# A graph kernel's setup: each partition loads 80 keys for a tile instead of whole rows of keys

## What was changed

A fold tile's edge is compared with the 80 keys in front of it and no longer with its whole tile and the one before. Partition p loads the 80 keys that end in front of its own edge: one transfer for each stream, in which every tile and partition is a piece of 320 bytes. A load holds up to eight rounds (five before), is compared by one instruction over all of its tiles and reduced by a second, and its rounds become ready together. A new check, `count_reach`, counts equal dst more than 80 edges apart; it has its own load on SyncE's queue. A copy of `prior` to PSUM goes. Order and form of the indirect writes stay.

```diff
+FOLD_LOAD = 8
+REACH = 80
+REACH_FROM = 36864
+REACH_ROW = 808
...
+    fold_in = [kinds[0][0][:, kinds[0][1]:kinds[0][1] + STREAMS * FOLD_LOAD * REACH].rearrange("p (t e) -> p t e", e=REACH) for kinds in row_at]
...
+    ROUNDS_OF_LOAD = [LOAD_ROUNDS[near] if c < SUM_CHUNKS else FOLD_LOAD for c, (n, near) in enumerate(CHUNKS)]
...
-        LOADED[n] = (16 if c >= SUM_CHUNKS else 32) + (LOADED[n - 2] if n >= 2 else 0)
+        LOADED[n] = (16 * STREAMS if c >= SUM_CHUNKS else 32) + (LOADED[n - 2] if n >= 2 else 0)
...
+        sp.dma_start(reach_i, bass.AP(dst.tensor, dst.offset + REACH_FROM - REACH, [[REACH_ROW, P], [1, REACH_ROW + REACH]])).then_inc(reach_loaded, 16)
-        sp.wait_ge(rows_loaded[0], 16)
+        sp.wait_ge(rows_loaded[0], LOADED[0])
...
+            if c >= SUM_CHUNKS:
+                for s in range(STREAMS):
+                    at = (CHUNK_AT[c] + s * size + i) * P - REACH
+                    act.dma_start(fold_in[n % 2][:, s * m:(s + 1) * m, :], bass.AP(key_rows.tensor, key_rows.offset + at, [[1, P], [P, m], [1, REACH]])).then_inc(rows_loaded[n % 2], 16)
+                return
...
-        v.tensor_copy(prior_ps, prior[:, :])
...
+        def count_reach():
+            dve.wait_ge(reach_loaded, 16)
+            link(v.tensor_copy(reach_f, reach_i))
+            link(v.tensor_tensor(reach_at[:, 0:REACH_ROW], reach_f[:, REACH:REACH + REACH_ROW], reach_f[:, 0:REACH_ROW], ALU.is_equal))
+            link(v.tensor_reduce(bad[:, 7:8], reach_at[:, 0:REACH_ROW], AX, ALU.add))
...
-                e = slice(at * P, (at + 2) * P)
-                for s, t in enumerate(round_tiles(rnd)):
-                    last = v.scalar_tensor_tensor(junk[:, s, 0:2 * P], keys[:, s, e], key[:, t:t + 1], prior_ps, ALU.is_equal, ALU.mult, accum_out=same_before[:, t - SUM_TILES:t - SUM_TILES + 1])
-                last.then_inc(rows_done, 1)
-                dve.wait_ge(rows_done, rnd + 1)
-                m = LOADS[load][2]
-                if at == m - 1:
+                if at == 0:
+                    m = LOADS[load][2]
...
+                    v.tensor_tensor(by_key(fold_same), by_key(fold_in[load % 2]), of_load(key, 0).unsqueeze(3).broadcast_to([P, STREAMS, m, REACH]), ALU.is_equal).then_inc(rows_done, m)
+                    dve.wait_ge(rows_done, rnd + m)
+                    fold(v.tensor_reduce(of_load(same_before, SUM_TILES), by_key(fold_same), AX, ALU.max))
...
+                    dve.sem_inc(adds_ready, 1)
```

More of the change, by code:

```diff
@@ L1177, in fast @@
     e_bias = sb("e_bias", [P, 8, D])
-    bad = sb("bad", [P, 8])
+    bad = sb("bad", [P, 9])
     bad_all = sb("bad_all", [1, 4])
@@ L1226, in fast @@
     junk = carve(STREAMS, 5 * P)
+    fold_same = junk.rearrange("p s e -> p (s e)")[:, 0:STREAMS * FOLD_LOAD * REACH].rearrange("p (t e) -> p t e", e=REACH)
     hot_lo = carve(2, HB, P)
+    reach_at = hot_lo.rearrange("p a t c -> p (a t c)")
+    reach_i = reach_at[:, 0:REACH_ROW + REACH].bitcast(I32)
+    reach_f = reach_at[:, REACH_ROW + REACH:2 * (REACH_ROW + REACH)]
+    assert REACH_FROM <= SUM_TILES * P - REACH and REACH_FROM + P * REACH_ROW >= DENSE_TILES * P and 2 * (REACH_ROW + REACH) <= 2 * HB * P
     hot_hi = carve(2, HB, NB + SPAN)
@@ L1234, in fast @@
     nth_tile = carve(FOLD_TILES)
-    fold_keep = carve(STREAMS, LOAD_ROUNDS[1], dt=I32)
-    fold_else = carve(STREAMS, LOAD_ROUNDS[1], dt=I32)
+    fold_keep = carve(STREAMS * FOLD_LOAD, dt=I32)
+    fold_else = carve(STREAMS * FOLD_LOAD, dt=I32)
     spill_top = carve(8)
@@ L1258, in fast @@
     row_at = [(u_sb, 0), (arena, 0)], [(x_sb, 0), (arena, STREAMS * ROW)]
+    assert STREAMS * FOLD_LOAD * REACH <= STREAMS * ROW
+    fold_in = [kinds[0][0][:, kinds[0][1]:kinds[0][1] + STREAMS * FOLD_LOAD * REACH].rearrange("p (t e) -> p t e", e=REACH) for kinds in row_at]
     row_in = [[z[:, at:at + STREAMS * ROW].rearrange("p (s e) -> p s e", s=STREAMS) for z, at in kinds] for kinds in row_at]
@@ L1346, in fast @@
     assert LN_BLOCKS % 2 == 0 and 2 * D == P and KVQ_STORES[-1][1] == LN_PAIRS
-    pads_set, consts, nat_loaded, w_loaded = sem("pads_set"), sem("consts"), sem("nat_loaded"), sem("w_loaded")
+    zeros_set, consts, nat_loaded, w_loaded = sem("zeros_set"), sem("consts"), sem("nat_loaded"), sem("w_loaded")
     nat_floats, nat_turned, nat_copied = sem("nat_floats"), sem("nat_turned"), sem("nat_copied")
-    bad_counted, bad_summed, pre, blank_set = sem("bad_counted"), sem("bad_summed"), sem("pre"), sem("blank_set")
+    bad_counted, bad_summed, pre = sem("bad_counted"), sem("bad_summed"), sem("pre")
     CLEARED = [((COLS, GROUP),)] + [((0, GROUP // 2), (GROUP // 2, GROUP))] * (GROUPS - 2) + [TOP_PIECES]
@@ L1368, in fast @@
     checks_made = sem("checks_made")
+    reach_loaded = sem("reach_loaded")
     key_stored = sem("key_stored")
@@ L1578, in fast @@
     LOADS = [(CHUNK_ORDER[0], sum(FIRST_LOADS[:z]), m) for z, m in enumerate(FIRST_LOADS)]
-    LOADS += [(c, i, min(LOAD_ROUNDS[CHUNKS[c][1]], CHUNKS[c][0] - i)) for c in CHUNK_ORDER[1:] for i in range(0, CHUNKS[c][0], LOAD_ROUNDS[CHUNKS[c][1]])]
+    ROUNDS_OF_LOAD = [LOAD_ROUNDS[near] if c < SUM_CHUNKS else FOLD_LOAD for c, (n, near) in enumerate(CHUNKS)]
+    LOADS += [(c, i, min(ROUNDS_OF_LOAD[c], CHUNKS[c][0] - i)) for c in CHUNK_ORDER[1:] for i in range(0, CHUNKS[c][0], ROUNDS_OF_LOAD[c])]
     assert sum(FIRST_LOADS) == CHUNKS[CHUNK_ORDER[0]][0]
@@ L1622, in setup_sp @@
     def setup_sp(sp):
-        sp.wait_ge(pads_set, 1)
+        sp.wait_ge(zeros_set, 1)
         for a, nat in ((dst, dst_nat), (src, src_nat), (edge_weight, w_nat)):
@@ L1628, in setup_sp @@
             sp.dma_start(nat[QF - FULL:QF - FULL + 1, QB - 1, 0:REST], a[QF * GE:E].rearrange("(p i) -> p i", p=1)).then_inc(done, 16)
-        sp.wait_ge(blank_set, 1)
+        sp.wait_ge(zeros_set, 2)
         sp.dma_start(dense_v[0:1, :], blank[0:1, :]).then_inc(dense_cleared[GROUPS - 1][-1], 16)
         clear(sp, GROUPS - 1, *TOP_PIECES[-1]).then_inc(dense_cleared[GROUPS - 1][-1], 16)
-        sp.wait_ge(rows_loaded[0], 16)
+        sp.dma_start(reach_i, bass.AP(dst.tensor, dst.offset + REACH_FROM - REACH, [[REACH_ROW, P], [1, REACH_ROW + REACH]])).then_inc(reach_loaded, 16)
+        sp.wait_ge(rows_loaded[0], LOADED[0])
         for h in range(len(TOP_PIECES) - 2, -1, -1):
@@ L1820, in load_rows @@
             size, near = CHUNKS[c]
+            if c >= SUM_CHUNKS:
[3 more added lines that the diff above has]
+                return
             at = (CHUNK_AT[c] + i - near) * P
-            for a, of in enumerate((key_rows,) if c >= SUM_CHUNKS else (key_rows, edge_weight)):
+            for a, of in enumerate((key_rows, edge_weight)):
                 rows = of[at:at + size * STREAMS * P].rearrange("(s e) -> s e", s=STREAMS)[:, 0:(m + 2 * near) * P]
@@ L1971, in setup_dve @@
             v.memset(nat[:, QB - 1, :], 0)
-        v.memset(w_nat[:, QB - 1, :], 0.0).then_inc(pads_set, 1)
-        v.memset(blank[:, :], 0.0).then_inc(blank_set, 1)
+        v.memset(w_nat[:, QB - 1, :], 0.0).then_inc(zeros_set, 1)
+        v.memset(blank[:, :], 0.0).then_inc(zeros_set, 1)
         dve.wait_ge(nat_loaded, 16 * 6)
@@ L1999, in setup_dve @@
         iota_ps = banks[:, 7, 0:P]
-        prior_ps = banks[:, 7, P:3 * P]
         v.tensor_copy(iota_ps, iota_f[:, :])
-        v.tensor_copy(prior_ps, prior[:, :])
         v.tensor_copy(dst_i, dst_f)
@@ L2038, in count_outside @@
         def count_outside():
-            v.memset(bad[:, :], 0.0)
+            v.memset(bad[:, 0:7], 0.0)
             link(v.tensor_tensor(rel[:, :], dst_f, base, ALU.subtract))
@@ L2092, in count_negative @@
             link(v.tensor_reduce(bad[:, 5:6], src_f, AX, ALU.add))
-            link(v.tensor_reduce(bad[:, 7:8], bad[:, 0:7], AX, ALU.add))
+            link(v.tensor_reduce(bad[:, 8:9], bad[:, 0:8], AX, ALU.add))
             dve.sem_inc(bad_counted, 1)
@@ L2205, in of_load @@
                     def of_load(z, first):
                         cols = z[:, CHUNK_AT[c] - first:CHUNK_AT[c] - first + size * STREAMS]
-                        return cols.rearrange("p (s i) -> p s i", s=STREAMS)[:, :, i + 1 - m:i + 1]
-                    v.tensor_scalar(fold_keep[:, :, 0:m], of_load(same_before, SUM_TILES), 0.0, -1.0, ALU.is_gt, ALU.add)
-                    fold(v.scalar_tensor_tensor(fold_else[:, :, 0:m], of_load(same_before, SUM_TILES), 0.0, of_load(trash, SUM_TILES), ALU.is_gt, ALU.mult))
@@ L2210, in setup_dve, with in_load, by_key @@
-                    fold(v.tensor_tensor(of_load(add_idx, 0), of_load(dense_idx, 0), fold_keep[:, :, 0:m], ALU.bitwise_and))
-                    fold(v.tensor_tensor(of_load(add_idx, 0), of_load(add_idx, 0), fold_else[:, :, 0:m], ALU.bitwise_or))
+                        return cols.rearrange("p (s i) -> p s i", s=STREAMS)[:, :, i:i + m]
+                    def in_load(z):
+                        return z[:, 0:STREAMS * m].rearrange("p (s i) -> p s i", s=STREAMS)
+                    def by_key(z):
```

(14 more changed lines are left out.)

## The computation

```python
def step(h, _):                                    # x 10, N = 12500 nodes, 200000 edges, 64 features
    agg = segment_sum(h[s] * wn[:, None], d, num_segments=n)
    return ((1.0 - ALPHA) * agg + ALPHA * feat_0, None)
...
src, dst = src[argsort(dst)], dst[argsort(dst)]    # inputs: the edges come sorted by dst
x = layernorm(x + L0(x, edge_weight, src, dst))    # the ten steps above
x = layernorm(x + L1(x, edge_attr, ...))           # one attention layer over the same edges
```

## The kernel as it stood

| | |
|---|---|
| median of 3 runs | 9453.57 us |
| the profiled execution, its span | 9451.7 us |
| setup: first and last dense write start | 43.5 us, 1438.3 us |
| GpSimd busy, whole span | 6980.4 us (74%) |
| VectorE busy, 200 to 400 us and 1200 to 1400 us | 190.5 us, 46.0 us |
| DMA, 0 to 600 us and 600 to 1000 us | 334 to 383 GB/s, 183 to 207 GB/s |

### Profiler output for the unedited kernel

The page is one execution under the profiler, slowest core; times in us unless marked ns, Lnnn a source line. Parts: engine busy times, 40 slices in busy tenths (PEclk is TensorE's granted clock), DMA queues, the critical chain, the costliest instruction groups (busy, mean ns, idle before and its releaser), DMA issues.

```text
span 9451.7 us, 147025 instructions
## 1 busy us (share of the span) xinstructions
PE 7974.5 (84%) x50439; PEld 4253.4 (45%) x50439; DVE 4550.7 (48%) x13997; ACT 5553.7 (59%) x7291; POOL 6980.4 (74%) x7533
## 2 busy tenths in 40 slices
PE   3877728999999999999999999999999766666666
PEld 3776613333333333333333333333333456666665
DVE  8999823333333333333333333333333555566666
ACT  2444306888888888888788888888888311111111
POOL 6777766777777777777777777777777577777776
PEclk5555559999999999999999999999999677677776
DMA  9993428999999999999999999999999555555554
GB/s 360 362 346 127 158 34 289 358 341 349 347 339 345 333 352 347 338 344 336 342 346 333 349 335 350 345 338 345 335 346 341 146 146 144 146 145 144 146 143 122
DMA packets 1397635, 2644.38 MB, mean 280 GB/s; under 512 B 684234, under 2 KB 723181, under 8 KB 1396624
## 3 DMA queue, kind: packets, MB, share of 16 engines
q1 hardware_dynamic: 989328, 2214.41, 65.7%
q0 software_dynamic: 233888, 257.77, 10.5%
q10 hardware_dynamic: 173664, 162.70, 5.4%
HBM read 2401.68 MB, written 232.39 MB: 279 GB/s over the span
## 4 chain that ended last, share of the span: by engine, by line
POOL 49%; PE 21%; issue 17%; DVE 9%; DMA 4%; ACT 1%; SPq 0%; DVEq 0%; POOLq 0%; ACTq 0%
POOL arena L1791 32%; PE banks L2636 16%; POOL arena L1807 16%; DVE arena L2128 4%; DVE arena L2199 2%; POOL dense L1760 2%; PE banks L2594 2%; DMA arena<-node_rows,src_idx 2%; PE banks L2698 1%; ACT arena L1842 1%; DVE arena L2218 1%; DMA dense<-arena 1%; PE banks L2691 1%; DMA x_sb<-key_rows 0%; PE banks L2736 0%
## 5 line engine op out<-in xcount | busy, mean ns | idle before, releaser
L1862 ACT ACTIVATE arena<-arena 128x1024 f32<-128x1024 f32 x4900 | 4760.9, 1044 | 1302.1 <-DMA arena<-dense 1252.8
L1791 POOL DMA_INDIRECT arena<-node_rows,src_idx x4528 | 4273.4, 944 | 1401.5 <-issue 1369.6
L2636 PE MATMUL banks<-arena,u_sb 128*64 128x512 f32 x11760 | 2606.7, 594 | 199.5 <-ACT arena L1862 199.4
L2636 PE MATMUL banks<-arena 128*64 128x512 f32 x12000 | 2658.9, 593 | 0.0
L1807 POOL DMA_INDIRECT arena<-kv_rows,src_idx x1563 | 1482.4, 948 | 544.8 <-issue 476.0
L2636 PEld LDWEIGHTS banks<-arena,u_sb 128*64 128x64 f32 x11760 | 859.6, 137 | 1626.1 <-issue 1537.9
L2636 PEld LDWEIGHTS banks<-arena 128*64 128x64 f32 x12000 | 884.0, 137 | 1446.8 <-issue 1369.8
L1760 POOL DMA_INDIRECT dense<-arena x1028 | 1009.5, 982 | 397.5 <-issue 322.4
L2340 DVE TENSOR_SCALAR arena<-banks,step_rel,w_tab 128x64 f32<-128x64 f32 x4538 | 1214.4, 337 | 116.5 <-DVE arena L2351 87.8
L2412 DVE MEMSET arena<- 128x128 f32 x510 | 83.9, 165 | 2003.9 <-PE banks L2691 1999.9
L1944 ACT ACTIVATE banks<-arena 128x64 f32<-128x64 f32 x196 | 44.6, 228 | 1670.8 <-DVEq L2496 1663.8
(11 more groups left out here) (301 smaller groups left out, 5321.4 us busy)
## 6 DMA issues: line engine op xcount, KB each, us to landing
arena<-dense SPq DMA_DIRECT2D x3490, 512.0 KB
dense<-blank SPq DMA_DIRECT2D x8, 13056.0 KB, 109.6
arena<-in_dst_dram SPq DMA_DIRECT2D x195, 512.0 KB
arena<-node_rows,src_idx POOLq DMA_INDIRECT x4528
dense<-blank SPq DMA_DIRECT2D x1, 50000.0 KB, 218.2
arena<-in_edge_attr_dram SPq DMA_DIRECT2D x195, 256.0 KB
x_sb<-key_rows ACTq DMA_DIRECT2D x27, 1792.0 KB
u_sb<-key_rows ACTq DMA_DIRECT2D x22, 1792.0 KB
```

The lines of the kernel that those rows point to most:

```text
L1791: gp.indirect_dma_start(out=rows_in[:, n % ROWS, s, :], out_offset=None, in_=rows, in_offset=bass.IndirectOffsetOnAxis(ap=idx.bitcast(U32) ...
L1862: nc.scalar.activation(planes[:, q % PLANES, half, :], ring[:, n % SLOTS, :], ACT.Relu, scale=-1.0 if half else 1.0).then_inc(planes_act, 1)
L2636: done = mm(banks[h * D:(h + 1) * D, sum_slot(k, g), :], u, rows[:, h * 512:(h + 1) * 512], start=first, stop=last, tile_position=(0, h * ...
```

## A guess before measuring

GpSimd's 1028 indirect writes, about 1315 us together, were taken to bound the stage. From 9454 us, minus 20 us for earlier VectorE and a lighter load queue, plus 45 us for late loads, it gave about 9478 us, range 9410 to 9560.

## On the chip

About level: a run takes 0.45% more time than it did.

The changed kernel took 9492.8 us (median of 4 runs, 9489.76 to 9495.29), the kernel before 9452.56 us beside it (9445.08 to 9457.66): a ratio of 1.0045, with a 95% interval of 1.003 to 1.0059. The forecast was 9478 us, within 9410 to 9560, and slower.

What follows compares the result with a forecast made beforehand.

Steps and rivals of the forecast that it cites:

- What bounds the stage: In the setup, GpSimd's 1028 indirect writes at 1.28 us each, about 1315 us together; saving VectorE work alone is worth nothing.
- The small gain of 20 us: In the summing rounds and load queue: VectorE done earlier and a lighter load queue together save 20 us.
- The loss of 45 us by late loads: Up to 600 us, some ten loads of 4096 small packets land late, costing 2 to 8 us each, about 45 us.
- the share that it gave to the fill: In the old loads, 0.15 to 0.2 us of each 3.5 KB packet's 0.43 to 0.5 us goes to the zero fill.
- priced the new comparison by the length of its instruction: On VectorE, two passes over 80 keys take about 0.17 us a tile against 0.50, nearly 200 us less over 804 tiles.

## Review

### Why the forecast held in its number and not in its cause

**Main cause.** The change made the kernel slower because its new comparison, one VectorE instruction of up to 2560 numbers a partition that reads both its tensors from SBUF, holds off the write that GpSimd starts while it runs. Such a write goes on only when the comparison is over: it takes 1.4 to 3.4 us in place of 0.96 and ends 0.82 to 0.84 us behind the comparison. There are 31 such comparisons, and 27 writes were held in this way, for 42.5 us together. The 1028 writes of the dense matrix, which set the end of the setup one after the other, became busy for 1052.1 us, 42.6 more than before, and the kernel took 40.2 us more. With nothing altered but the edges' own keys read from PSUM, the writes were busy for 1013.1 us and the kernel took 9451.4 us, the time before. With the comparison done twice it took 9535.1 us.

The Trainium skill has this rule. "GPSIMD Engine Reference", section "Specifications", names contention of GpSimd's SBUF interfaces "with DVE instructions in a 2-port perf mode or with two SBUF inputs", and the trace agrees: 3.14 us for a write that starts under such an instruction, 0.96 us under one as long with an input in PSUM. "SBUF — State Buffer", section "Who interferes with whom", says that such an instruction contends with GpSimd instructions that read SBUF. An indirect write takes its row numbers and its values from tiles in SBUF, so the runs fit that; they do not show which access was held off. A write that was already running when the comparison started was not held (0.96 us), and the comparison under it was not either (2.81 us in most cases).

**What bounds the stage: right.** The forecast said that GpSimd's writes, at 1.28 us each, fill the setup and that less work for VectorE is worth nothing by itself. VectorE worked 200.7 us less, and the time did not fall; it did not fall either with the hold-off removed (9451.4 us against 9451.8).

**The small gain of 20 us: wrong.** It was to come from a lighter load queue and from VectorE being done earlier. The wait for the zero fill did go (14.3 us), but waits for VectorE and for earlier writes took 6.3 and 9.1 us of it back. And VectorE was not done earlier: its last comparison of the summing rounds (the last 56, which add the weights of equal keys) starts at 1326 us, before it was at 1232. From 100 to 1200 us it waits 274.8 us for TensorE to free the buffers of the degree sums, where it waited 30.4 us. TensorE in turn waits for ScalarE (407.8 us in that time, 355.2 before), which scales these sums' inputs and also issues the loads; ScalarE stands idle for 104.4 us in six gaps in which the profile shows nothing but its issues; it had no such gap before. With the edges' own keys in PSUM the last one starts at 1330 us with the 80-key pieces and at 1244 us with long pieces in their place (the keys for seven tiles as one piece of 3.4 KB), so the form of the loads and its slow issues account for 86 us. Even then VectorE is no earlier than before the change: it still waits 223.4 us for TensorE there, and the chain through the three engines sets its pace.

**The loss of 45 us by late loads: the failed step.** The forecast put 43 to 51 us on a load of 4096 small packets, against the 41 us in which GpSimd writes its 32 tiles, and so 2 to 8 us of stall for each of ten loads. The loads did become as slow as that: three that VectorE waited for came 32, 53 and 66 us behind their first issue, and a single issue took up to 14 us. VectorE waited 43.3 us for one of them. What failed is the step from there to GpSimd: from 100 to 1100 us GpSimd waited 0.6 us in all for VectorE. VectorE was more than one load ahead; even behind its wait of 43.3 us it ended that load's comparison at 526.3 us, and GpSimd started the first of its writes at 561.5 us, 35 us later. The term measures about nothing, and the new loads alone, with a comparison that reads PSUM, took 9454.7 us, 1.0004 of the time before (0.9995 to 1.0013). Two slips of working stand beside it. A packet of 3.5 KB at 360 GB/s over 16 engines takes 0.16 us by the forecast's own figures and not 0.25, so the share that it gave to the fill is too small; and 9454 - 20 + 45 is 9479.

**What the forecast passed over.** It priced the new comparison by the length of its instruction and then dropped it, since the bound engine does not wait for its result. It did not ask what else an instruction on VectorE does to GpSimd while it runs. The diff had the hint: the old comparison had its second tensor copied to PSUM first, and the change takes just this copy out. That 9478 us lies near 9492.8 us, and on the right side, is luck: a loss of 45 us and a gain of 20 us were in the sum that were not there, and a loss of 40 us was there that was not in the sum.

**How much and how.** The loss goes with the length of one instruction more than with the sum, because a held write waits for the end of the instruction that runs. The same comparison in four instructions of 0.8 us gave 9457.4 us, 8.4 us above the kernel before beside it; in eight of 0.49 us 9454.7 us, 5.7 above and not clear of it; the old one, 804 instructions of 0.48 us, read from SBUF entirely, took 9456.4 us, 4.6 above and not clear of it. So each of three small repairs takes back most of the loss of 40.2 us (four pieces 32 us, eight pieces 34.5 us, an input in PSUM all of it), and none gains anything over the kernel before. The lowest time has the edges' keys in PSUM and the loads as long pieces: 9446.6 us, 0.9995 (0.9986 to 1.0004), no difference that can be told.

**Open.** Why the same 80-key loads make the kernel slower when they are asked for earlier (9462.1 us with the keys in PSUM, against 9451.4) was read from one wait of 11.7 us: the four issues of a load held ScalarE for 30.1 us, and with it TensorE, VectorE and GpSimd. No run tested it. Which access of the indirect write is held off was not tried either.

### What to carry to other kernels

When an engine sets the pace, ask of every change on other engines not only whether the bound engine waits for the result, but what it shares with it while the instruction runs: between VectorE and GpSimd, count the SBUF inputs and the length of the longest single instruction. Several short instructions merged into one long one save their overhead, and turn hold-offs that cost next to nothing into a few that cost up to 2.4 us each; one small copy of an input to PSUM (0.18 us a load here) avoids it. A copy to PSUM that looks useless in a tuned kernel may be there for this reason, so measure before it is dropped. And a slow producer costs nothing while it is further ahead than it is late: here VectorE lost 43.3 us to one load, and GpSimd next to nothing.

### What the runs showed of the hardware that was not expected

- An indirect write on GpSimd of 0.96 us that started under a VectorE instruction of 2.81 us with two SBUF inputs took 3.1 us; all 27 such writes ended 0.82 to 0.84 us behind the instruction. A reduction of 2.82 us with one SBUF input, or a comparison of 2.82 us with one SBUF and one PSUM input, left it at 0.96 us.
- A write that was already running when such an instruction started was not held: 0.95 to 0.96 us, with 0.02 to 0.79 us of it done.
- Between VectorE instructions with two SBUF inputs that follow each other without a gap, GpSimd gets in: four of 0.8 us cost two writes 0.08 and 0.20 us.
- An issue of a transfer of 1024 pieces of 320 bytes held ScalarE's queue for up to 14.0 us (up to 18.4 us when asked for earlier; the median is 1.1 to 1.3 us); one with 512 pieces of 3.4 KB held it for 0.37 us.
- The comparison of 2560 numbers takes 2.82 us with its second input in PSUM and 2.81 to 2.86 us with it in SBUF: PSUM cost VectorE nothing here.
